# Gate and up projections summed in three banks with weights -1, 0, 1 and row scales on the sums

## The edit

The first three of the four input blocks no longer multiply by the scale before the transpose. Blocks 0 and 1 keep the bare -1, 0, 1 and have a bank each; blocks 2 and 3 share a bank, with block 3 multiplied by the ratio of its scale to block 2's and split into high and low. Weights of -1, 0, 1 have no low part, so a step's gate takes 2 + 2 + 5 matmuls in place of 12, and so does up. ScalarE scales the first bank into SBUF, VectorE adds the other two, each times its scale; gate and up use the same three banks in turn. The one-hot build's row of indices moves from PSUM to SBUF to make room.

```diff
-        wgu = [sb(ffn, f"wgu_{n}", [P, 2 * FB, DK, P], F32R) for n in ("hi", "lo")]
+        wgu_hi = sb(ffn, "wgu_hi", [P, 2 * FB, DK, P], F32R)
+        wgu_lo = sb(ffn, "wgu_lo", [P, 2 * FB, P], F32R)
+        wscale = sb(ffn, "wscale", [P, 2 * FB, DK - 1], F32)
...
-                    nc.vector.tensor_tensor(q[0], q[0], bc(scale.unsqueeze(2), full), ALU.mult).then_inc(done, 1)
 
                 def wide(q):
-                    j = q % 2
+                    j, at = q % 2, q // 2 + q % 2 * FB
                     dve.wait_ge(w_in[j], (q // 2 + 1) * 16)
-                    quantize(wraw[:, j], [wq[:, j], under_q[:, 0:DK]], DK, s["wq"])
+                    quantize(wraw[:, j], [wq[:, j], under_q[:, 0:DK]], DK)
+                    own.step(nc.vector.tensor_copy(wscale[:, at, :], sc[:, 0, 0:DK - 1]))
+                    own.step(nc.vector.reciprocal(sc[:, 1, 0:1], sc[:, 0, DK - 2:DK - 1]))
+                    own.step(nc.vector.tensor_mul(sc[:, 2, 0:1], sc[:, 0, DK - 1:DK], sc[:, 1, 0:1]))
+                    nc.vector.tensor_scalar(wq[:, j, DK - 1, :], wq[:, j, DK - 1, :], sc[:, 2, 0:1], None, ALU.mult).then_inc(s["wq"], 1)
...
-                    nc.vector.tensor_tensor(wgu[1][:, at].rearrange("p a c -> p (a c)"), pW[:, j].rearrange("p a c -> p (a c)"),
-                                            wgu[0][:, at].rearrange("p a c -> p (a c)").bitcast(F32), ALU.subtract).then_inc(s["lo_done"], 1)
+                    nc.vector.tensor_tensor(wgu_lo[:, at, :], pW[:, j, DK - 1, :], wgu_hi[:, at, DK - 1, :].bitcast(F32),
+                                            ALU.subtract).then_inc(s["lo_done"], 1)
...
-            pG = pb(ctx, "pG", [P, 4 * P], F32)
-            pU = pb(ctx, "pU", [P, 4 * P], F32)
+            pG = [pb(ctx, f"pGc{e}", [P, 4 * P], F32) for e in range(3)]
+            pU = pG
             pB = pb(ctx, "pB", [P, DK, P], F32)
             pB_flat = pB[:].rearrange("p a b -> p (a b)")
             acc = pB_flat[:, 0:P]
-            tiota = pb(ctx, "tiles_c", [P, 512], F32)[:, 0:P]
+            tiota = sb(ctx, "tiles_c", [P, P], F32)[:]
+            gate_sum = sb(ctx, "gate_sum", [P, 4 * P], F32)
+            up_sum = sb(ctx, "up_sum", [P, 4 * P], F32)
...
-                def hidden(ps, i, g, f, which):
-                    hi, lo = (w[:, which * FB + f] for w in wgu)
+                def hidden(ps, g, f, which, e):
+                    hi, lo = wgu_hi[:, which * FB + f], wgu_lo[:, which * FB + f, :]
                     x_hi, x_lo = xT[g][:, 0], xT[g][:, 1]
                     n = len(GROUPS[g]) * P
-                    terms = [(w, v, c) for c in range(DK) for w, v in ((hi, x_hi), (hi, x_lo), (lo, x_hi))]
-                    for m, (w, v, c) in enumerate(terms):
-                        last = nc.tensor.matmul(ps[:, 0:n], w[:, c, :], v[:, c, :], start=(m == 0), stop=(m == len(terms) - 1))
+                    terms = [(hi[:, e, :], x_hi[:, e, :]), (hi[:, e, :], x_lo[:, e, :])]
+                    if e == 2:
+                        terms += [(hi[:, 3, :], x_hi[:, 3, :]), (hi[:, 3, :], x_lo[:, 3, :]), (lo, x_hi[:, 3, :])]
+                    for m, (w, v) in enumerate(terms):
+                        last = nc.tensor.matmul(ps[:, 0:n], w, v, start=(m == 0), stop=(m == len(terms) - 1))
                     return last
 
                 def gate(i, g, f):
+                    step = steps_before(i, g, f)
                     if f == 0:
 
                         wait_alone(pe, s["xT_lo"], i * G + (GROUPS[g][-1] + 2), s["fence_pe"])
-                    wait_alone(pe, s["silu"], steps_before(i, g, f) + 1, s["fence_pe"])
-                    hidden(pG, i, g, f, 0).then_inc(s["gate_ps"], 1)
+                    wait_alone(pe, s["up_a"], step + 1, s["fence_pe"])
+                    hidden(pG[0], g, f, 0, 0).then_inc(s["gate_ps"], 1)
+                    wait_alone(pe, s["up_b"], 2 * step + 1, s["fence_pe"])
+                    hidden(pG[1], g, f, 0, 1).then_inc(s["gate_ps"], 1)
+                    wait_alone(pe, s["up_b"], 2 * step + 2, s["fence_pe"])
+                    hidden(pG[2], g, f, 0, 2).then_inc(s["gate_ps"], 1)
 
                 def up(i, g, f):
-                    wait_alone(pe, s["hmul"], steps_before(i, g, f) + 1, s["fence_pe"])
-                    hidden(pU, i, g, f, 1).then_inc(s["up_ps"], 1)
+                    step = steps_before(i, g, f)
+                    wait_alone(pe, s["gate_a"], step + 1, s["fence_pe"])
+                    hidden(pU[0], g, f, 1, 0).then_inc(s["up_ps"], 1)
+                    wait_alone(pe, s["gate_b"], 2 * step + 1, s["fence_pe"])
+                    hidden(pU[1], g, f, 1, 1).then_inc(s["up_ps"], 1)
+                    wait_alone(pe, s["gate_b"], 2 * step + 2, s["fence_pe"])
+                    hidden(pU[2], g, f, 1, 2).then_inc(s["up_ps"], 1)
...
+                    act.wait_ge(s["silu"], step + 1)
+                    act.wait_ge(s["gate_ps"], 3 * step + 1)
+                    nc.scalar.activation(gate_sum[:, 0:n], pG[0][:, 0:n], ACT.Identity, scale=wscale[:, f, 0:1]).then_inc(s["gate_a"], 1)
                     act.wait_ge(s["h_lo"], step + 1)
-                    act.wait_ge(s["gate_ps"], step + 1)
-                    nc.scalar.activation(sil[:, 0:n], pG[:, 0:n], ACT.Silu).then_inc(s["silu"], 1)
+                    act.wait_ge(s["gate_b"], 2 * step + 2)
+                    nc.scalar.activation(sil[:, 0:n], gate_sum[:, 0:n], ACT.Silu).then_inc(s["silu"], 1)
 
                 def up(i, g, f):
                     step, n, slot = steps_before(i, g, f), len(GROUPS[g]) * P, (g * FB + f) % 2
+                    act.wait_ge(s["hmul"], step + 1)
+                    act.wait_ge(s["up_ps"], 3 * step + 1)
+                    nc.scalar.activation(up_sum[:, 0:n], pU[0][:, 0:n], ACT.Identity, scale=wscale[:, FB + f, 0:1]).then_inc(s["up_a"], 1)
...
+                def gate(i, g, f):
+                    step, n = steps_before(i, g, f), len(GROUPS[g]) * P
+                    dve.wait_ge(s["gate_a"], step + 1)
+                    for e in (1, 2):
+                        dve.wait_ge(s["gate_ps"], 3 * step + e + 1)
+                        if e == 2:
+                            dve.wait_ge(s["gate_b"], 2 * step + 1)
+                        nc.vector.scalar_tensor_tensor(gate_sum[:, 0:n], pG[e][:, 0:n], wscale[:, f, e:e + 1], gate_sum[:, 0:n],
+                                                       ALU.mult, ALU.add).then_inc(s["gate_b"], 1)
+
                 def up(i, g, f):
                     step, n, slot = steps_before(i, g, f), len(GROUPS[g]) * P, (g * FB + f) % 2
+                    dve.wait_ge(s["up_a"], step + 2)
+                    for e in (1, 2):
+                        dve.wait_ge(s["up_ps"], 3 * step + e + 1)
+                        if e == 2:
+                            dve.wait_ge(s["up_b"], 2 * step + 3)
+                        nc.vector.scalar_tensor_tensor(up_sum[:, 0:n], pU[e][:, 0:n], wscale[:, FB + f, e:e + 1], up_sum[:, 0:n],
+                                                       ALU.mult, ALU.add).then_inc(s["up_b"], 1)
+                    dve.wait_ge(s["up_b"], 2 * step + 4)
                     dve.wait_ge(s["silu"], step + 2)
-                    dve.wait_ge(s["up_ps"], step + 1)
-                    nc.vector.tensor_tensor(sil[:, 0:n], pU[:, 0:n], sil[:, 0:n], ALU.mult).then_inc(s["hmul"], 1)
+                    nc.vector.tensor_tensor(sil[:, 0:n], up_sum[:, 0:n], sil[:, 0:n], ALU.mult).then_inc(s["hmul"], 1)
```

More of the change, by code:

```diff
@@ L863, in _, with quantize @@
                 own = Steps(dve, s["dve"])
-                def quantize(w, q, n, done):
+                def quantize(w, q, n):
                     full = (P, n, P)
@@ L886, in wide_rest @@
                     dve.wait_ge(s["hi"], q + 1)
-                    nc.vector.tensor_tensor(wgu[1][:, at].rearrange("p a c -> p (a c)"), pW[:, j].rearrange("p a c -> p (a c)"),
-                                            wgu[0][:, at].rearrange("p a c -> p (a c)").bitcast(F32), ALU.subtract).then_inc(s["lo_done"], 1)
+                    nc.vector.tensor_tensor(wgu_lo[:, at, :], pW[:, j, DK - 1, :], wgu_hi[:, at, DK - 1, :].bitcast(F32),
+                                            ALU.subtract).then_inc(s["lo_done"], 1)
                 def down(i):
                     dve.wait_ge(wd_in, (i + 1) * 16)
-                    quantize(wdraw[:], [wdq[:], under_q[:]], FB, s["d_wq"])
+                    quantize(wdraw[:], [wdq[:], under_q[:]], FB)
+                    nc.vector.tensor_tensor(wdq[:], wdq[:], bc(sc[:, 0, 0:FB].unsqueeze(2), (P, FB, P)), ALU.mult).then_inc(s["d_wq"], 1)
                     dve.wait_ge(s["d_wq"], i + 1)
@@ L1055, in wide @@
                     act.wait_ge(s["ps"], q + 1)
-                    nc.scalar.copy(wgu[0][:, q // 2 + q % 2 * FB].rearrange("p a c -> p (a c)"),
+                    nc.scalar.copy(wgu_hi[:, q // 2 + q % 2 * FB].rearrange("p a c -> p (a c)"),
```

(7 more changed lines are left out.)

## What the kernel has to compute

```python
def _quantize_weight(w, group_size):
    o, i = w.shape
    wg = w.reshape(o, i // group_size, group_size)
    scale = jnp.mean(jnp.abs(wg), axis=-1, keepdims=True) + EPS
    wq = jnp.clip(jnp.round(wg / scale), -1.0, 1.0) * scale
    return wq.reshape(o, i)
...
gate = _bitlinear(x, w_gate)      # 512 -> 1408, group_size 128: four scales per row
up = _bitlinear(x, w_up)
h = jax.nn.silu(gate) * up
return _bitlinear(h, w_down)      # 1408 -> 512
```

## Baseline

| | |
|---|---|
| time, median of three runs | 5474.16 us |
| profiled execution: its own time | 5481.7 us |
| its span in the trace | 5480.0 us |
| TensorE matmul busy (share of span) | 3035.9 us (55%) |
| VectorE busy | 1942.8 us (35%) |
| ScalarE busy | 1054.4 us (19%) |
| mean granted TensorE clock | 0.746 of full speed |
| feed-forward stage in the trace | about 2455 to 3715 us |

### One profiled run, no edit

The page is one execution under the profiler, slowest core; times in us unless marked ns, Lnnn a source line. Parts: engine busy times, 40 slices in busy tenths (PEclk is TensorE's granted clock), DMA queues, the critical chain, the costliest instruction groups (busy, mean ns, idle before and its releaser), DMA issues. The chain is left out here.

```text
span 5480.0 us, 57642 instructions
## 1 busy us (share of the span) xinstructions
PE 3035.9 (55%) x16329; PEld 2089.5 (38%) x16330; DVE 1942.8 (35%) x3572; ACT 1054.4 (19%) x1689; POOL 2161.8 (39%) x2187
## 2 busy tenths in 40 slices
PE   7311115542001111129999999994666666666789
PEld 7300004541000000018777777882222223223367
DVE  8300007898001000005445444533223233233366
ACT  3100004540000000003333322321001111111244
POOL 0577760000777777750000000004555545544244
PEclk9555557775555555559999999996888787877789
DMA  3100001210100000002323222235555555655455
GB/s 101 25 9 9 8 8 41 69 41 4 24 3 3 3 7 7 3 14 91 97 79 103 85 83 95 90 98 152 173 176 159 179 158 165 181 164 161 139 184 155
DMA packets 237096, 458.24 MB, mean 84 GB/s; under 512 B 80956, under 2 KB 102700, under 8 KB 236866
## 3 DMA queue, kind: packets, MB, share of 16 engines
q0 software_dynamic: 112384, 235.97, 16.7%
q1 hardware_dynamic: 124482, 219.41, 12.5%
HBM read 388.49 MB, written 73.25 MB: 84 GB/s over the span
## 5 line engine op out<-in xcount | busy, mean ns | idle before, releaser
L1725 POOL DMA_INDIRECT rows<-xn_rows,srcT x784 | 744.0, 949 | 660.3 <-DVEq L2188 433.1
L120 POOL DMA_INDIRECT msg_c<-hid_rows,srcT x784 | 812.0, 1036 | 258.3 <-issue 256.4
L1874 PE MATMUL pV<-rows,oh 128*128 x2240 | 653.9, 437 | 345.1 <-issue 297.4
L120 POOL DMA_INDIRECT msg_b<-hid_rows,srcT x464 | 471.7, 1017 | 152.1 <-issue 148.2
L1109 PE MATMUL pG<-parts,los 128*128 128x200 bf16 x1920 | 255.5, 289 | 487.3 <-issue 463.2
L1874 PEld LDWEIGHTS pV<-rows,oh 128*128 x2240 | 237.9, 107 | 747.1 <-issue 600.7
L1708 POOL IOTA bases<- 128x49 f32 x1 | 0.2, 183 | 1302.8 <-POOLq L339 1302.8
L1344 PE MATMUL acc<-wd,hT 128*128 128x512 f32 x1617 | 431.6, 410 | 130.2 <-issue 127.6
L1319 PE MATMUL pG<-xT,wgu_hi 128*128 128x512 f32 (+1 forms) x1232 | 375.3, 384 | 124.0 <-issue 81.0
L1319 PE MATMUL pU<-xT,wgu_hi 128*128 128x512 f32 (+1 forms) x1232 | 373.6, 383 | 122.0 <-issue 65.1
L1109 PEld LDWEIGHTS pG<-parts,los 128*128 128x128 bf16 x1920 | 200.3, 113 | 537.5 <-issue 495.3
(11 more groups left out here) (383 smaller groups left out, 4519.2 us busy)
## 6 DMA issues: line engine op xcount, KB each, us to landing
wd<-wd_rows SPq DMA_DIRECT2D x154, 512.0 KB
we<-in_L_ffn_expert_w SPq DMA_DIRECT2D x16, 1024.0 KB
msg_c<-hid_rows,srcT POOLq DMA_INDIRECT x784
x_rows<-xr SPq DMA_DIRECT2D x49, 256.0 KB, 3.7
xn_rows<-pair SPq DMA_DIRECT2D x49, 256.0 KB
rows<-xn_rows,srcT POOLq DMA_INDIRECT x784
res<-x_rows SPq DMA_DIRECT2D x49, 256.0 KB
x_rows<-agg SPq DMA_DIRECT2D x49, 256.0 KB
```

What stands on the lines that cost most here:

```text
L120: nc.gpsimd.indirect_dma_start(msg[:, c, :], None, table, bass.IndirectOffsetOnAxis(ap=srcT[:, c:c + 1], axis=0)).then_inc(landed[u % 2], 16)
L1725: nc.gpsimd.indirect_dma_start(rows[:, u % RING, c, :], None, xn2_rows, bass.IndirectOffsetOnAxis(ap=srcT[:, u * Q + c:u * Q + c + 1], axi ...
L1874: last = nc.tensor.matmul(pV[:, ds(to, 1), :].rearrange("p a d -> p (a d)"), oh[:, ds(to, 1), c, :].rearrange("p a d -> p (a d)"), rows[:, ...
```

## Forecast, written ahead of the run

The prediction took VectorE's work and waits to bound the changed feed-forward stage: 1025 us of work, 293 us of waits less 70 us filled, plus 130 us for other chains, about 1380 us against 1260. Forecast 5595 us, range 5450 to 5720.

## Timing with the edit

Change in run time: +5.0%.

The changed kernel takes 5754.39 us (median of 8 runs, 5732.95 to 5761.08) beside 5476.41 us for the kernel before on the same chip (8 runs, 5467.44 to 5493.33). The ratio is 1.0498, with a 95% interval of 1.0478 to 1.0518: 278 us slower. The forecast was slower, 5595 us, with a range of 5450 to 5720 us, so the measured time lies above the range.

The account below looks back on a forecast made before the run.

Parts of the forecast that it names:

- The first step of the prediction: Feed-forward stage: TensorE sets the pace, its 36 matmuls fill a four-tile step of 8.36 us; six fewer per step save 187 us.
- The additions: Four PSUM additions per feed-forward step, new on VectorE, at 751 ns or 0.6 us each: 416 us.
- the heavy builds: One-hot builds on VectorE in the feed-forward stage, 2.8 us each, falling into single steps and so hindering tight packing.
- the term for VectorE's waits: Feed-forward stage: 293 us waiting for ScalarE, some 70 us of it filled by other work, plus some 130 us for other chains.
- the layer's other chains: Waits in the feed-forward stage for the layer's other chains, put at some 130 us.
- the work, put at 1025 us: VectorE's busy time in the feed-forward stage, rising from about 611 us to some 1025 us with the additions.
- the 70 and the 130 us: Feed-forward stage: some 70 us of other VectorE work filling the gaps, and some 130 us of waits for other chains.
- the copy of the hidden rows: VectorE's wait in each feed-forward step for ScalarE's copy of the hidden rows, 0.76 us.
- the Silu with the scaling of up's first bank: VectorE's wait behind the gate sum in each step, about 1.3 us with the handoffs, 1.1 us with three tiles.
- The way to the other side: Feed-forward stage: other VectorE work fills the gaps, TensorE still leads, the whole 187 us stays: 5287 us; faster had 0.16.

## Review

### Why the prediction was right in direction and too small

The main cause: VectorE, and not TensorE, already set the length of the 42 steps that hold a one-hot build; the change gave it four additions in every step and put it, in its program order, in front of ScalarE's Silu and TensorE's next banks. These 42 steps grew from 416 to 596 us, and the 81 steps with other VectorE work from 650 to 746 us. With the additions left out the ratio to the kernel before falls from 1.0498 to 1.012, so they cost 3.8%. With the waits behind VectorE gone too it is 0.986, so these cost 2.6%. The removed matmuls give back only 1.9% (the kernel before with nine matmuls in place of twelve ran at 0.981). The additions were taken out first, with the waits in place; what each would cost taken out in the other order was not measured.

- The first step of the prediction was that TensorE sets the pace of the whole stage, so that six matmuls less per step are worth 187 us. It failed in the steps with a build: there VectorE never waited for TensorE in the kernel before, and with nine matmuls the 42 steps took 419 us in place of 416. In the kernel before, nine matmuls were worth about 104 us, all of it in the other steps. The prediction took VectorE's average share, half of the time, as if it held in every step. The 187 us were not a term of the forecast time, which was VectorE's work and waits added up.
- The additions were put at 416 us of VectorE time. Right: 420.7 us in the trace. Of the run they cost about half, 208 us; the rest is covered by time in which VectorE waits when it has no additions.
- That VectorE can't be packed tightly, and that the heavy builds fall into single steps, was right. With 19 of the 20 tables of each build left out of the changed kernel, the 42 builds of the stage were 106 us shorter and the stage 100 us. Putting the removed matmuls back added only about 53 us of 187.
- The step of the sum that failed is the term for VectorE's waits. The prediction had 293 us for ScalarE's Silu with the scaling of up's first bank and for its copy of the hidden rows, less 70 us filled with other work, and 130 us for the layer's other chains: 353 us. In the changed kernel VectorE is busy for 901.45 us of the 1400 us from 2500 to 3900; over the stage of about 1522 us (2455 to 3977) that is some 980 us of work and 542 us of idle time. So the waits were short by about 190 us, and the work, put at 1025 us, was too high by 45; the stage came out 142 us longer than the 1380 us forecast. The other 17 us of 5754 - 5595 come from the medians, which lie further apart than the profiled executions. For the 70 and the 130 us the prediction named no measured row.
- Which waits they were was missed as well. For the copy of the hidden rows the prediction had about 109 us, and 105.2 us were measured. For the Silu with the scaling of up's first bank it had 185 us, a wait in every step; VectorE waited there in 44 of the 154 steps, 44.8 us in all. What it had as 130 less 70 us, everything else, came to some 400 us of the idle time. The largest wait in it is the copy of the output rows, 86.6 us, since ScalarE takes that up behind the Silu, and the Silu waits for a sum that VectorE makes behind its build. With the Silu moved behind this work, and all additions kept, the ratio fell from 1.0498 to 1.0332.
- The way to the other side, in which VectorE's other work fills its gaps and TensorE leads, did not come about: in two stretches in the middle of the stage TensorE was busy for 76 and 82 us in 100, and over 2500 to 3900 us it waited 214 us for VectorE's sums.

The Trainium skill, "VectorE: DVE Perf Modes", section "The TRN2 errata", gives 691 ns for an fp32 tensor_tensor on 512 elements; the trace of the changed kernel agrees, with 692 ns for the product with up and for the subtraction. The added scalar_tensor_tensor takes 750 ns in the trace, and that is the price that counts here.

### What to carry to other kernels

Before work is moved to an engine that is half idle, look at the steps one by one and not at its share: in an in-order stream of uneven steps, the free time may all lie in the light ones, and a saving on the other engine is then lost in the heavy ones. Here nine matmuls in place of twelve changed the 42 heavy steps from 416 to 419 us. When an engine becomes the one that releases buffers or starts another engine's work, whoever waits for it also waits for what stands ahead in its order; here these waits cost 2.6% even with the added work itself taken out. If such a handoff can't be avoided, put independent work of the waiting engine ahead of it: moving the Silu behind ScalarE's other work was worth 1.7%.

### What had not been expected of the hardware

TensorE runs slower behind its stalls. The timeline of TensorE in a step with a build of the changed kernel, lines of equal shape:

```profile
2646.94 2.03 PE L1330 MATMUL pGc<-xT,wgu_hi 128*128 128x512 f32 x8
...
2654.47 2.83 PE L1330 MATMUL pGc<-xT,wgu_hi 128*128 128x512 f32 x6 [4.80 <-DVE gate_sum L1518]
```

Eight matmuls run in 2.03 us ahead of the stall; behind the stall of 4.80 us six take 2.83 us. The stretch from 2654.5 us on shows the granted clock in its eighth column, 0.59 of full speed, so most of it is at the lower of the two levels, 1.2 GHz:

```profile
2654.50:2657.30 2.80, 2.77 (x7) 1.73 (x7) 0.75 (x2) 2.12 (x4) 0.00 (x0) 0.59 0.00 0
```

Over 2500 to 3900 us the mean granted clock is 0.87, where it was 0.99 from 2500 to 3700 us before, and TensorE's busy time over the run hardly fell, with 924 matmuls fewer. The Trainium skill, "TensorE: Matmul & The Clock Gate", Part 1, describes a gate with these two rates that falls to the lower one when TensorE idles; the trace agrees, with six matmuls in 2.83 us behind the stall and eight in 2.03 us ahead of it. The low clock comes behind the stalls and is not the main cause: VectorE waited for TensorE 9.3 us, and 41.9 us more for a ScalarE scaling that hangs on TensorE, and with the removed matmuls put back the steps with a build took 598 us in place of 596, so TensorE is not on the path there. What the low clock costs by itself was not measured.
